# Second matrices of all experts kept on chip, eight result buffers, unrolled expert loops, and a scatter to token order in the second expert stage

### What is the reference?

```python
# x: (4, 512, 128) float32; mod = (silu(c) @ wmod), one row of six vectors per batch
h = layernorm(x) * (1 + ca) + sa
x = x + ga * L0_attention(h)              # 16 heads, relative keys and values, softmax
h = layernorm(x) * (1 + cb) + sb
x = x + gb * L0_ffn(h)
h = layernorm(x) * (1 + ca1) + sa1
x = x + ga1 * L1_attention(h)             # 16 heads, causal linear attention
h = layernorm(x) * (1 + cb1) + sb1
return x + gb1 * L1_ffn(h)

def L0_ffn(x):                            # 14 experts, 128 -> 256 -> 128, top 1
    probs = softmax(x @ router_w); a = argmax(x @ router_w)
    y = gelu(x @ w1[a] + b1[a]) @ w2[a] + b2[a]      # for each token, its expert a
    return y * probs[a]

def L1_ffn(x):                            # 8 experts, 128 -> 2*512, 512 -> 128, top 1
    e = argmax(softmax(x @ router_w + router_b))
    a, g = split(x @ w1[e] + b1[e], 2)
    return (a * sigmoid(g)) @ w2[e] + b2[e]
```

### What does the change do?

The second matrices and second biases of all experts of a stage are loaded once, ahead of the stage, and stay on chip. The load per tile holds the first matrix and the first bias only, in ten slots (first stage) and eight (second). TensorE and VectorE read a tile's expert number from `t_e` into a register and address the second matrix and bias by it. All gathered tiles have a place of their own, so a gather waits only for the one eight before it, and the copy of the index column is gone; there are eight result buffers instead of four. All loops over tiles are unrolled. In the first stage the copy of the turned tile moves from ScalarE to VectorE. In the second stage ScalarE signals each activated part, and GpSimd scatters each result by token number to `results_by_token`, in the same loop as the gathers, eight tiles behind them; rows without a token go to spare rows. SyncE then waits for all scatters and loads the results back by four plain transfers of one batch each, in place of 16 gathers.

```diff
-UT = 4
+XS = 8
+YS = 8
+SLOTS = (10, 8)
...
-        x_row = in_k4(2432, 512).rearrange("p (u d) -> p u d", u=UT)
-        y_row = in_k4(2944, 512).rearrange("p (u d) -> p u d", u=UT)
+        y_row = in_k4(2432, YS * D).rearrange("p (u d) -> p u d", u=YS)
...
-        widths = [(E, f1, F, f1 // P, f1 + F + f1 // P + D) for E, f1, F in ((E0, F0, F0), (E1, 2 * F1, F1))]
-        expert = [big[:, 0:UT * w[4]].rearrange("p (u w) -> p u w", u=UT) for w in widths]
+        nbias = (F0 // P, 2 * F1 // P)
+        widths = (F0 + nbias[0], 2 * F1 + nbias[1])
+        expert = [ring[:, 0:SLOTS[n] * widths[n]].rearrange("p (u w) -> p u w", u=SLOTS[n]) for n in range(2)]
+
+        def stays(buf, lo, E, w):
+            return buf[:, lo:lo + E * w].rearrange("p (e w) -> p e w", e=E)
+
+        w2_stay = (stays(ring, SLOTS[0] * widths[0], E0, F0), stays(later, 0, E1, F1))
+        b2_stay = (stays(ring, SLOTS[0] * widths[0] + E0 * F0, E0, D), stays(ring, SLOTS[1] * widths[1], E1, D))
+        x_row = [later[:, lo:lo + T * D].rearrange("p (j d) -> p j d", d=D) for lo, T in ((2048, T0), (4096, T1))]
 
         def expert_parts(n):
 
-            f1, F, nb = widths[n][1:4]
-            e = expert[n]
-            return (e[:, :, 0:f1], e[:, :, f1:f1 + F].rearrange("p u (f d) -> p u f d", d=D),
-                    e[:, :, f1 + F:f1 + F + nb], e[:, :, f1 + F + nb:f1 + F + nb + D])
+            e, f1 = expert[n], (F0, 2 * F1)[n]
+            return e[:, :, 0:f1], w2_stay[n], e[:, :, f1:f1 + nbias[n]], b2_stay[n]
...
+        y_tok = nc.dram_tensor("results_by_token", [B * L + TMAX * P, D], F32).ap()
         y_list = nc.dram_tensor("results_by_expert", [T0 * P, D], F32).ap()
...
-                def load(j, u, E=E, n=n):
-
-                    e = sp.value_load(t_e[0:1, cut(j)], min_val=0, max_val=E - 1)
-                    return expert[n][:, u, :], expert_rows[n][bass.ds(e, 1), :, :].rearrange("e p w -> p (e w)")
-
-                def refill(j, u, before=before, load=load):
-                    dst, src = load(j, u)
-                    sp.wait_ge(y_ready, before + j - UT + 1)
-                    sp.dma_start(dst, src).then_inc(s_tile[u], 16)
-
+                def load(j):
+
+                    e = sp.value_load(t_e[0:1, j:j + 1], min_val=0, max_val=E - 1)
+                    u = j % SLOTS[n]
+                    sp.dma_start(expert[n][:, u, :], expert_rows[n][bass.ds(e, 1), :, :].rearrange("e p w -> p (e w)")).then_inc(s_tile[u], 16)
+
+                if n:
+                    sp.wait_ge(at_turned, 1)
+                else:
+                    sp.wait_ge(rel_ready, NU)
+                    sp.wait_ge(val_ready, NU)
+                sp.dma_start(w2_stay[n].rearrange("p e w -> p (e w)"), t[f"w2_{n}"]).then_inc(s_w2, 16)
+                sp.dma_start(b2_stay[n].rearrange("p e w -> p (e w)"), t[f"b2_{n}"]).then_inc(s_b2, 16)
                 for c in range(B):
                     sp.wait_ge(x_modded, B * n + c + 1)
                     sp.dma_start(x_rows[L * c:L * c + L, :].rearrange("(c p) d -> p c d", p=P),
                                  x_norm[:, CT * c:CT * c + CT, :]).then_inc(s_put, 16)
                 sp.wait_ge(r_tile, n + 1)
-                for u in range(UT):
-                    dst, src = load(u, u)
-                    sp.dma_start(dst, src).then_inc(s_tile[u], 16)
-                with sp.Fori(1, T // UT) as k:
-                    for u in range(UT):
-                        refill(k * UT + u, u)
-                for j in range(T // UT * UT, T):
-                    refill(j, j % UT)
+                for j in range(SLOTS[n]):
+                    load(j)
+                for j in range(SLOTS[n], T):
+                    sp.wait_ge(y_ready, before + j - SLOTS[n] + 1)
+                    load(j)
+                if n:
+                    for u in range(YS):
+                        sp.wait_ge(s_yrow[n][u], 16 * len(range(u, T, YS)))
+                    for c in range(B):
+                        sp.dma_start(x_norm[:, CT * c:CT * c + CT, :],
+                                     y_tok[L * c:L * c + L, :].rearrange("(c p) d -> p c d", p=P)).then_inc(s_got[1][c], 16)
...
-                def index(j, u):
-
-                    known = isinstance(j, int)
-                    if not known or j >= 1:
-                        pool.wait_ge(s_idx, before + j)
-                    if not known or j >= UT:
-                        pool.wait_ge(x_turned, before + j - UT + 1)
-                    pool.tensor_copy(idx_cur[:, u:u + 1], tok_of[:, cut(j)]).then_inc(s_idx, 1)
-
-                def gather(u):
-                    pool.indirect_dma_start(out=x_row[:, u, :], out_offset=None, in_=x_rows,
-                                            in_offset=bass.IndirectOffsetOnAxis(ap=idx_cur[:, u:u + 1], axis=0)).then_inc(s_xrow[u], 16)
+                def gather(j):
+
+                    if j >= XS:
+                        pool.wait_ge(s_xrow[j % XS], 16 * uses((XS, XS), n, j - XS))
+                    pool.indirect_dma_start(out=x_row[n][:, j, :], out_offset=None, in_=x_rows,
+                                            in_offset=bass.IndirectOffsetOnAxis(ap=tok_of[:, j:j + 1], axis=0)).then_inc(s_xrow[j % XS], 16)
 
                 pool.wait_ge(s_put, 16 * B * (n + 1))
                 pool.wait_ge(r_tok, n + 1)
-                index(0, 0)
-                for j in range(1, UT):
-                    index(j, j)
-                    gather(j - 1)
-                with pool.Fori(1, T // UT) as k:
-                    for u in range(UT):
-                        index(k * UT + u, u)
-                        gather((u - 1) % UT)
-                for j in range(T // UT * UT, T):
-                    index(j, j % UT)
-                    gather((j - 1) % UT)
-                pool.wait_ge(s_idx, before + T)
-                gather((T - 1) % UT)
-                for u in range(UT):
-                    pool.wait_ge(s_yrow[u], 16 * (used(n, u) + -(-(T - u) // UT)))
+                if n:
+                    def scatter(j):
+
+                        pool.wait_ge(y_ready, before + j + 1)
+                        pool.indirect_dma_start(out=y_tok, out_offset=bass.IndirectOffsetOnAxis(ap=tok_to[:, j:j + 1], axis=0),
+                                                in_=y_row[:, j % YS, :], in_offset=None).then_inc(s_yrow[n][j % YS], 16)
+
+                    for j in range(T + XS):
+                        if j < T:
+                            gather(j)
+                        if j >= XS:
+                            scatter(j - XS)
+                    return
+                for j in range(T):
+                    gather(j)
+                for u in range(YS):
+                    pool.wait_ge(s_yrow[n][u], 16 * len(range(u, T, YS)))
                 for c in range(NT):
                     pool.indirect_dma_start(out=x_norm[:, c, :], out_offset=None, in_=y_list,
-                                            in_offset=bass.IndirectOffsetOnAxis(ap=pos[:, c:c + 1], axis=0)).then_inc(s_got[c // CT], 16)
+                                            in_offset=bass.IndirectOffsetOnAxis(ap=pos[:, c:c + 1], axis=0)).then_inc(s_got[0][c // CT], 16)
...
+                found = W[2][:, 0:TMAX]
+                if n == 0:
+                    dve.tensor_scalar(tok_of[:, :], found, -1.0, 0.0, ALU.add, ALU.max).then_inc(r_tok, 1)
+                else:
+                    dve.tensor_scalar(tok_of[:, :], found, -1.0, 0.0, ALU.add, ALU.max)
+                    link(dve.scalar_tensor_tensor(t_s[:, :], found, 0.0, spare, ALU.is_equal, ALU.mult))
+                    dve.scalar_tensor_tensor(tok_to[:, :], found, -1.0, t_s[:, :], ALU.add, ALU.add).then_inc(r_tok, 1)
...
-                    dve.wait_ge(s_got[c], 16 * CT * (n + 1))
+                    dve.wait_ge(s_got[n][c], (16 * CT, 16)[n])
...
-                def gate(j, u):
-
-                    dve.wait_ge(e_act, before + j + 1)
+                def ready(j):
+
+                    dve.wait_ge(x_turned, before + j + 1)
+                    dve.tensor_copy(xT[:, j % 2, :], W[4 + j % 2][:, 0:P]).then_inc(x_ready, 1)
+
+                def gate(j):
+
                     for f in range(F // P):
-                        ins = dve.scalar_tensor_tensor(hid[:, u % 2, f, :], W[2 * (u % 2)][:, P * f:P * f + P], b1[:, u, f:f + 1],
-                                                       hid[:, u % 2, f, :], ALU.add, ALU.mult)
+                        dve.wait_ge(e_act, T0 + F // P * j + f + 1)
+                        ins = dve.scalar_tensor_tensor(hid[:, j % 2, f, :], W[2 * (j % 2)][:, P * f:P * f + P],
+                                                       b1[:, j % SLOTS[n], f:f + 1], hid[:, j % 2, f, :], ALU.add, ALU.mult)
                     ins.then_inc(e_mul, 1)
 
-                def keep(j, u, stored):
+                def keep(j):
+
                     dve.wait_ge(e_done, before + j + 1)
-                    if stored is not None:
-                        dve.wait_ge(s_yrow[u], stored)
```

(193 more changed lines are left out.)

### What did one profiled run look like?

How to read it: one execution, slowest core, us unless ns; L and a number is a source line. 1 busy time by engine, 2 the same in 40 slices (tenths; PEclk the granted TensorE clock), 3 DMA queues, 4 the chain that set the end, 5 groups by cost and what they waited for, 6 DMA issues and landing times.

```text
span 969.4 us, 22377 instructions
## 1 busy us (share of the span) xinstructions
PE 748.9 (77%) x8869; PEld 503.0 (52%) x8869; DVE 546.5 (56%) x1244; ACT 408.3 (42%) x980; POOL 284.8 (29%) x305
## 2 busy tenths in 40 slices
PE   4829999999999999999999544670588984268850
PEld 3405666665566656666666343660454563268750
DVE  5706666667656676666666772113667568624322
ACT  3606555655555565555654313430223231033320
POOL 0013332322233233332331005526042420033215
PEclk9959999999999999999999856875689896579995
DMA  8430033010410104002000115771000000079843
GB/s 298 59 40 1 2 52 50 2 23 2 74 28 2 23 6 82 15 9 76 2 2 2 22 44 149 224 170 50 3 1 2 0 1 25 21 246 285 272 139 81
DMA packets 36613, 62.72 MB, mean 65 GB/s; under 512 B 8816, under 2 KB 24432, under 8 KB 36400
## 3 DMA queue, kind: packets, MB, share of 16 engines
q1 hardware_dynamic: 25632, 51.33, 19.6%
q0 software_dynamic: 2688, 5.51, 3.3%
q10 hardware_dynamic: 8208, 4.66, 1.6%
HBM read 52.83 MB, written 8.65 MB: 63 GB/s over the span
## 4 chain that ended last, share of the span: by engine, by line
PE 66%; DMA 13%; DVE 11%; POOL 4%; issue 3%; ACT 1%; SPq 1%; ACTq 0%; POOLq 0%; DVEq 0%
PE banks L1178 15%; PE banks L1237 14%; PE banks L1244 9%; DMA ring<-in_experts_dram 7%; PE banks L1279 6%; PE banks L1295 6%; DMA q<-query_halves 3%; POOL x_norm L492 3%; PE banks L1389 2%; PE banks L1465 2%; PE banks L1495 2%; PE banks L1211 2%; PE banks L1486 2%; PE banks L1400 1%; PE banks L1386 1%
## 5 line engine op out<-in xcount | busy, mean ns | idle before, releaser
L1041 ACT ACTIVATE probs<-banks,neg_max 128x512 f32<-128x512 f32 x256 | 176.1, 688 | 211.7 <-DVE neg_max L649 211.1
L649 DVE TENSOR_REDUCE neg_max<-banks 128x1 f32<-128x512 f32 x256 | 175.7, 686 | 116.0 <-PE banks L1244 115.7
L1237 PE MATMUL banks<-rel_k,q2st 128*128 128x512 f16 x512 | 156.3, 387 | 24.2 <-POOL q2st L447 22.4
L443 POOL TENSOR_TENSOR qst<-q,cst_h 128x512 f16<-128x512 f16 x64 | 66.5, 1039 | 302.7 <-PE banks L1244 297.4
L1178 PEld LDWEIGHTS banks<-cst,probs 128*128 128x128 f32 x1024 | 128.1, 141 | 49.6 <-issue 0.6
L1178 PE MATMUL banks<-cst,probs 128*128 128x128 f32 x1024 | 153.8, 273 | 0.0
L644 DVE COPY ring<-banks 128x512 f32<-128x512 f32 x128 | 88.4, 690 | 61.3 <-PE banks L1178 59.9
L1244 PE MATMUL banks<-k,qst 128*32 128x512 f16 x1024 | 102.8, 391 | 0.0
L1279 PE MATMUL banks<-ring,rel_v 128*16 128x128 f32 x2048 | 100.3, 273 | 0.3 <-DVE ring L644 0.3
L447 POOL TENSOR_TENSOR q2st<-q,cst_h 128x512 f16<-128x512 f16 x64 | 88.0, 1375 | 35.6 <-DMA q<-query_halves 35.6
L1048 ACT COPY ring<-banks 128x512 f32<-128x512 f32 x128 | 74.0, 578 | 2.6 <-PE banks L1178 1.5
(11 more groups left out here) (196 smaller groups left out, 1019.5 us busy)
## 6 DMA issues: line engine op xcount, KB each, us to landing
ring<-in_experts_dram SPq DMA_DIRECT2D x23, 836.0 KB, 5.9
ring<-in_experts_dram SPq DMA_DIRECT2D x29, 321.0 KB, 3.9
q<-query_halves SPq DMA_DIRECT2D x64, 128.0 KB
rel_v<-in_rel_v_dram SPq DMA_DIRECT2D x1, 3584.0 KB, 17.2
results_by_expert<-k ACTq DMA_DIRECT2D x52, 64.0 KB, 3.7
tokens<-x_norm SPq DMA_DIRECT2D x8, 256.0 KB, 2.2
q<-in_x_dram SPq DMA_DIRECT2D x4, 256.0 KB, 5.0
query_halves<-q SPq DMA_DIRECT2D x8, 128.0 KB, 2.1
```

The costliest lines, as they stand in the source:

```text
L443: pool.tensor_tensor(qst[:, u], bc(q4[:, lb % 2].rearrange("p b q l -> p (b q) l")[:, :, lanes].unsqueeze(3), shape), bc(m_h4.unsqueeze(1) ...
L649: dve.tensor_reduce(neg_max[:, n % 3:n % 3 + 1], scores_bank(n), AX.X, ALU.max, negate=True).then_inc(max_ready, 1)
L1041: act.activation(probs[:, n % 3, :], scores_bank(n), ACT.Exp, bias=neg_max[:, n % 3:n % 3 + 1], accum_out=row_sum[:, b, g:g + 1]).then_inc ...
L1237: pe.matmul(scores_bank(n), q2st[:, u, HQ * b:HQ * b + HQ].rearrange("p q l h -> p (q l h)"), rel_k[:, half, XW - L - QG * g:XW - QG * g], ...
```

### How long did it take before?

| what | value |
| --- | --- |
| time, median of 3 runs | 978.35 us (972.42 to 1028.11) |
| the profiled execution's own time | 971.27 us |
| its span | 969.4 us |
| mean granted TensorE clock | 0.887 |
| PE busy | 748.9 us (77%) |
| DVE busy | 546.5 us (56%) |
| ACT busy | 408.3 us (42%) |
| POOL busy | 284.8 us (29%) |
| DMA moved | 62.72 MB, mean 65 GB/s |

### What did the forecast say?

The prediction saw waits for expert loads in both expert stages and 16 gathers at the end as the time to save, with register reads costing part. 13 + 9 + 12 = 34 us from about 974 gave 940 us, range 922 to 957.

### Faster or slower?

The edit saved 5.4% of the run time.

| what | before | after |
| --- | --- | --- |
| time, median | 975.38 us (967.29 to 1028.11, 4 runs) | 920.77 us (916.39 to 923.35, 4 runs) |
| ratio of the runs, 95% interval | | 0.946 (0.938 to 0.954) |
| the profiled execution's own time | 971.27 us | 916.39 us |
| its span | 969.4 us | 914.6 us |

A forecast was written before the change was run, and what follows sets the result against it.

The forecast's parts named there:

- the three terms: First expert stage 13 us less, second expert stage 9 us less, end of the kernel 12 us less.
- 2.9 us of matmuls per tile: Second expert stage: TensorE's time per tile at full clock, about 2.9 us, where the stage took 3.64 us per tile.
- The step that failed: Both expert stages: TensorE reads a register for every tile, estimated at up to 0.6 us.
- the charge: Register-read cost inside the forecast time per tile: 1.75 us in the first expert stage, 3.25 us in the second.
- The first stage's term: First expert stage: smaller loads and ten slots take loads off the path; 1.75 us per tile against 2.2, 13 us less.
- The end: After the last result: one scatter, four plain loads and four batches on VectorE replace 16 gathers, 12 us less.
- The way to end slower: Both expert stages: register reads drain TensorE 2 us per tile, clock at 0.50, 1000 us in all; chance of slower 0.02.
- the two early loads of 2.7 and 2.6 MB: Loads of second matrices and biases ahead of each expert stage: run behind arithmetic and cost nothing.

### Why the kernel got faster, and where the prediction was right and wrong

**The outcome.** The kernel went from 975.4 to 920.8 us, a ratio of 0.946 (0.938 to 0.954); in the two profiled executions 54.8 us went: 19.5 in the first expert stage, 16.1 in the second, 15.7 at the end, and 3.5 in the two stretches between them and ahead of them, which vary by as much between the runs. The prediction had 940 us, from 34 us saved (13, 9 and 12), with a range of 922 to 957; the median lies 1.2 us under it, and the ratio, put on the 978.35 us known then, gives 925.7. The direction and the three places were right; each of the three terms was too small.

**The main cause.** In both expert loops TensorE waited for expert loads, and the change took these waits away. The group of the first stage's first products, before and after (busy us, mean ns; idle time before them and what ended it):

```profile
L1389 PE MATMUL banks<-k,ring 128*128 128x128 f32 x116 | 24.1, 342 | 15.4 <-DMA ring<-in_experts_dram 14.9 <-ACT k L1087 0.3
```

```profile
L1408 PE MATMUL banks<-k,ring 128*128 128x128 f32 x116 | 20.3, 300 | 0.4 <-DVE k L886 0.2
```

So 14.9 us of waits for loads went in the first stage, and in the second 11.2 became 0.0. Such a wait comes from a slot's turn: a slot is loaded, its tile multiplied, its result finished, and only then is the slot loaded again. More slots and narrower loads both shorten it. With everything of the change kept but four slots instead of ten and eight, the kernel took 946.3 us (0.970 of before), the first stage 75.1 us instead of 51.7 and the second 82.3 instead of 75.6. But 13.8 and 2.4 us of these differences are register reads of SyncE and VectorE that the change itself puts on the turn and that many slots hide: with four slots and these reads ahead of their waits, the kernel took 930.9 us (0.962 of before) and the stages 61.3 and 79.9. With the rest of the change and the reads moved, four slots are thus enough for 9.9 us of the first stage's gain (71.2 to 61.3) and 11.8 of the second's (91.7 to 79.9), and the slots beyond four bring the other 9.6 and 4.3. With six slots the stages took 57.0 and 75.5 us. The width of the loads was worth 4.6 and 6.8 us: that much longer were the stages with four slots and loads filled up to the old width, with the reads behind the waits in both runs. If the width is worth as much with the reads ahead, some 5 us in each stage are left for the rest of the change (unrolled loops, no index copies, eight result buffers, another engine for a copy). No run took these back, so they are not told apart. Of the 35.6 us in the two loops, then, 13.9 are shown for the slots, 11.4 for the width under that condition, and 10 stay open.

**What bounds the loops now.** In the first stage GpSimd issues a gather each 1.25 us, without a wait for anything in the trace (start us, us; idle before, in brackets), and the gathers are 49.6% of the chain that ended this stage:

```profile
612.91 0.94 POOL L477 DMA_INDIRECT rel_v<-tokens,tok_of  x1 [0.30 <-issue]
614.15 0.95 POOL L477 DMA_INDIRECT rel_v<-tokens,tok_of  x1 [0.30 <-issue]
```

and a tile takes as long. TensorE is not the limit there: without its register reads and VectorE's it was busy 8.4 us of 10 instead of 9.8 (605 to 615 us), at the same pace (71 and 70 records). In the second stage TensorE has no idle time once it runs at full clock, and does a tile each 2.79 us (L1405 and L1408 are a tile's first products, L1418 the second products):

```profile
855.37 0.89 PE banks L1405 x8
856.26 0.89 PE banks L1408 x8
857.15 0.89 PE banks L1418 x8
...
858.16 0.89 PE banks L1405 x8
```

The prediction took 2.9 us of matmuls per tile. The row that it read this from, 9.05 us for 81 records of which a tile has 25, gives 2.79, which is what was measured.

**The step that failed.** The prediction charged the register reads of TensorE, 0.53 us per tile in the first stage (1.75 us where TensorE's work was 1.22) and 0.35 in the second (3.25 where it had 2.9). It took the length of a read, from SyncE's first load, for its cost. The length was about right: 0.30 us for the read and 0.15 us for its arithmetic. But TensorE's queue does it while the matmuls ahead are still running. With the reads of TensorE and VectorE taken out (so that every tile uses expert 0's second matrix and bias), the kernel took 916.9 us and the stages 50.0 and 74.5 us, 1.7 and 1.1 us less, which is 0.06 and 0.05 us per tile. The Trainium skill, page DMA: Bandwidth & Descriptors, section on latency and other measured facts, puts the floor of a `tensor_load` at about 600 ns; the reads here took 0.27 us on SyncE and 0.30 on TensorE and VectorE in the median, and the measurement decides.

In the second stage the results came 3.42 us apart before (863.50 to 938.85 us, 22 steps) and 2.73 after (839.62 to 899.73): 0.69 us saved per tile, where the forecast had 3.64 less 3.25, 0.39. Without the charge its sum, 3.64 less 2.9 for 23 tiles, gives 17 us, near the 16.1 measured, but in part by luck, as 3.64 holds the start of the stage and 2.9 was read too high.

In the first stage the results came 2.09 us apart before (596.71 to 655.10 us, 28 steps) and 1.41 after (594.20 to 633.57), where the forecast had 2.2 and 1.75: 0.68 us saved per tile instead of 0.45. Here the forecast without the charge would have been too large: 2.2 less 1.22 for 29 tiles is 28 us, against 19.5 measured. What it lacked, by the trace, is the gathers, which GpSimd issues each 1.25 us. By luck the charge stood partly in their place.

**Where a read does cost.** The same reads on SyncE and VectorE stand behind a semaphore wait. With four slots, moved ahead of it, they took the first stage from 75.1 to 61.3 us. That is why four slots with small loads were slower in this stage than the kernel before (71.2 us), whose SyncE read ahead of its wait and whose VectorE read nothing. With ten slots TensorE has no wait for loads left in this stage, so by the trace these reads are off the path too; no run moved them in that kernel.

**The first stage's term.** The prediction said that the load leaves the path because of fewer bytes and ten slots, which is true of the two together; it did not tell them apart, and four slots did not do it: with them and the reads ahead of the waits, TensorE still waited 8.3 us for loads. (The profile's unit has 129 and 516 KB per load where the prediction wrote 132 and 528; nothing hangs on that.) The clock is part of the gain: the same 260 matmul records took 44.7 us of busy time before and 37.5 after. As the mean of its two levels, 0.50 (1.2 GHz) and 1.00 (2.4 GHz), the granted clock was 0.81 from 592 to 656 us before and 0.95 from 590 to 636 us after, and 0.83 (590 to 656 us) with four slots, where TensorE stood in waits for loads. The windows before and after (us, busy us of PE, PEld, DVE, ACT and POOL, granted clock, DMA share, GB/s):

```profile
592.00:656.00 64.00, 44.74 (x260) 39.07 (x260) 8.46 (x29) 26.77 (x88) 29.78 (x51) 0.81 0.75 194
```

```profile
590.00:636.00 46.00, 37.48 (x260) 32.39 (x259) 14.47 (x57) 19.45 (x59) 23.73 (x26) 0.95 0.73 155
```

**The end.** Forecast were 12 us, from one scatter of 4 us, loads of 4 and sums of 1.6 per batch. From the start of the last result to the start of the last batch's sum passed 25.0 us before and 10.6 after, so 14.4 us less. The last scatter had landed 2.8 us after the last result began (2.2 after its own issue), the first load was there 3.2 us later, and a batch took 1.53 us: the scatter was put some 1.2 us too high and the loads, of which only the first is waited for, some 0.8. Another 1.3 us went behind that point, from 5.6 to 4.3 us, where the prediction had no term; together these are the 15.7 us. With the old end alone put back the kernel took 933.8 us and the end 29.8 us.

**The way to end slower**, a drain of TensorE by 2 us per tile at the lower clock, did not come: the second stage ran at a clock of 1.00 from 840 to 900 us. That the two early loads of 2.7 and 2.6 MB cost nothing was right as far as the trace tells: the time up to the first gather (587.4 us before, 585.2 after) and the time between the stages (188.8 and 187.6) did not grow.

### What carries over to other kernels?

Where an engine waits for loads and the DMA engines are not full (share 0.68 here with four slots), follow the buffer's turn in the chain of waits, from release to load to release, and see what stands on it. The pace at one number of buffers, scaled by that number, is a first forecast of what more buffers bring: 2.22 us per tile with four slots gave 1.48 for six, and 1.58 was measured, as the loads landed later; with ten another limit, the gathers, came first. Look for that next limit before the saving is written down. Keeping part of the data resident pays twice, by the bytes and by the room for more buffers of the rest. Put register reads ahead of the semaphore wait that they follow when buffers are few: here, with four slots, that was worth 13.8 us. On TensorE the matmuls already queued hid them.

### What did the runs show of the hardware that I had not expected?

With four slots, register reads of SyncE and VectorE of 0.4 to 0.5 us each, arithmetic included, made 13.8 us over 29 tiles by standing behind their waits instead of ahead of them. With ten slots, those of VectorE, still behind the wait, and of TensorE made 1.7 us together.

The DMA engines can be full at a low rate. When the changed kernel's first stage runs its gathers of 512-byte rows, stores of the same and loads of about 1 KB a row, the share is near or at 1 (0.95 and 1.02, so the share itself is a few hundredths rough) at 133 and 128 GB/s, while the kernel before, in its second stage with loads of 6,688 bytes a row, moved 310 GB/s at a share of 0.94:

```profile
615.00:620.00 5.00, 4.92 (x38) 4.34 (x37) 1.95 (x8) 2.51 (x8) 3.78 (x5) 1.00 0.95 133
620.00:625.00 5.00, 3.17 (x25) 2.64 (x23) 1.56 (x6) 1.62 (x6) 1.05 (x2) 1.00 1.02 128
```

```profile
870.00:880.00 10.00, 8.13 (x69) 7.50 (x69) 3.00 (x12) 3.90 (x15) 2.87 (x6) 1.00 0.94 310
```

The last gathers of that stage land late: TensorE waits for the last of them until 628.00, 7.6 us after the last issue at 620.41. By the trace, that and the pace of the gathers are the next limits of this stage, and no run here tried to lift them.
